# All weighted values of an attention head in one block at the end of the next head, in place of two or three blocks

## The chip, the cores and the metric

The kernel runs on the 8 cores of one Trainium2 chip. Each core takes one of the 8 batch elements and runs the same program on it; the cores exchange nothing. The time is the device time of the slowest core, in microseconds.

## The reference

One layer: gated cross attention, then a gated mixture of experts. Per core x is 256 x 128 and the context 1601 x 128; there are 16 heads of width 64.

```python
def _L0_xattn_ref(inputs_q, inputs_kv, Wq, bq, Wk, bk, Wv, bv, Wo, bo):
    q = jnp.einsum('bsd,dhf->bshf', inputs_q, Wq) + bq
    k = jnp.einsum('bsd,dhf->bshf', inputs_kv, Wk) + bk
    v = jnp.einsum('bsd,dhf->bshf', inputs_kv, Wv) + bv
    q = q / jnp.sqrt(jnp.asarray(DH, q.dtype))
    scores = jnp.einsum('bqhf,bkhf->bhqk', q, k)
    probs = jax.nn.softmax(scores, axis=-1)
    x = jnp.einsum('bhqk,bkhf->bqhf', probs, v)
    out = jnp.einsum('bqhf,hfd->bqd', x, Wo) + bo
    return out
...
x = x + jnp.tanh(g_xattn[0]) * _L0_xattn_ref(_layernorm(x, axis=-1), ctx_1024, ...)
x = x + jnp.tanh(g_ffn[0]) * _L0_ffn_ref(_layernorm(x, axis=-1), ...)
```

`_L0_ffn_ref` is one shared expert and seven routed ones (the best two weighted per token), each `silu(x @ wg) * (x @ wu) @ wd` with 352 hidden columns. The change touches only the `einsum('bhqk,bkhf->bqhf', probs, v)` of the attention.

## The kernel before

The program is written by hand for each engine: one list of instructions each for TensorE, VectorE, ScalarE, GpSimd and the load queue, tied by semaphores. Nothing schedules them; each engine runs its list in order, and a waiting instruction holds everything behind it.

The attention is a loop over the heads n = 0 to 15. In head n TensorE does three things interleaved: the scores of head n, the work that turns the probabilities of head n-1 into weighted values, and preparation for later heads. The steps on TensorE, with their names in the code:

- `score_chunk(n, qt, c)`: scores of the query tile qt (0 or 1, 128 queries each) against chunk c (0 to 3) of the 1601 keys, three products each, into bank c of the score tile S. VectorE takes the maximum of each chunk (`chunk_maximum`), of the row (`row_maximum`) and makes the shift (`exp_shift`); ScalarE then does the exponential of chunks 0 and 1 (part 0) and of 2 and 3 (part 1) of that query tile out of S into `probs`. The chunks of query tile 1 use the same four banks, so `score_chunk(n, 1, 0)` waits for part 0 of the exponential of query tile 0.
- `transpose_probs(n, g)`, g = 0 to 6: turns the probabilities, four tiles at a time (g = 6: the last, 65 wide, of both query tiles), into one of the two banks T; VectorE copies them to `probsT` (`copy_probs`), which frees the bank.
- `weighted_values(n, g)`, g = 0 to 3: for each of 4, 4, 4 and 1 key tiles one product of the values `vs` (64 columns wide) with `probsT` (256 queries) into the bank PV. Even key tiles write partitions 0 to 63 and odd ones 64 to 127, that is the two column halves of TensorE. ScalarE copies PV to `o_sb` (`copy_o`) at the start of the head after.
- `project(n)`: `o_sb` times Wo (stacked twice, so that the two halves add up) into the bank QO, accumulated by VectorE (`accumulate`).
- `values(q, g)`: values of four heads for one or two key tiles, into QO, copied to `vs` by ScalarE (`copy_v`). A table of tickets (`v_tickets`) spreads them: in heads 1 to 13 one of these products stands in the middle of the head, behind `transpose_probs(n - 1, 5)`: two tiles wide, in heads 5, 9 and 13 one.
- `queries(n + 1)`: the queries of the next head times Wk, into QO, made into two parts by ScalarE (`qA_hi`) and VectorE (`qA_lo`). `queries_pair(p)`: the queries of two heads, once in each even head up to 12, into QO.

There is one bank QO for `project`, `values`, `queries`, `queries_pair` and `sum_crow`. The helper `qo_for` makes each of them wait until the result before it has been read out of QO: by VectorE (semaphore `qo_free`) or, for values, by ScalarE (`v_copied`). A transpose waits the same way for one of the two banks T (`t_free`).

In head 1 two tiles of values stand on both sides of the first block of weighted values. In head 3 `sum_crow` stands where an even head has `queries_pair`, and in head 1 `transpose_wk(2)`, which needs a bank T. After head 15 the weighted values of head 15 run alone in one block.

A float32 product of this kind is two records of the trace (the 13 products of a head are 26 records of L1084); a float32 transpose and a product of the split parts are one each.

Of the kernel before, what the change touches and what calls it, by code (L numbers as in the profile page):

```python
# [68 lines left out]
def v_tickets(n):  # L69

    if n == 0:
        return [], [(0, 4)]
    q, place = (n + 2) // QH, (n + 2) % QH
    if place == 3:
        return [], [(q + 1, 0)] if q + 1 < H // QH else []
    if q >= H // QH:
        return [], []
    return [(q, 1 + 2 * place)], [(q, 2 + 2 * place)]
# [58 lines left out]
def build(nc, x, ctx, g_xattn, g_ffn, Wq, bq, Wk, bk, Wv, bv, Wo, bo,  # L137
# [119 lines left out]
    def drains(n, g):  # L257
        return n == H - 1 and g in DRAIN
# [675 lines left out]
    def _(pe):  # L934
# [22 lines left out]
        def transpose_wk(i):  # L957
            bank = bank_for(("wkT", i))
            pe.wait_ge(wk_loaded if i else wk0_loaded, 16)
            j0, m = WKT_GROUPS[i]  # L960
            for j in range(m):
                last = pe.transpose(bank[:, j * P:(j + 1) * P], wk_raw[:, (j0 + j) * P:(j0 + j + 1) * P], ident[:, :])
            last.then_inc(t_full, 1)

        def transpose_ctx(g):
            bank = bank_for(("ctx", g))
            pe.wait_ge(ctx_loaded[g], 16)
            t0, m = CTX_GROUPS[g]
            n = KLAST if g == 3 else P
            for i in range(m):  # L970
                last = pe.transpose(bank[:, i * P:i * P + n], ctx_raw[0:n, t0 + i, :], ident[0:n, 0:n])
            last.then_inc(t_full, 1)
# [18 lines left out]
        def q_dot_bk(i):  # L991

            if i:
                qo_for("c")
            bank = QO if i else PV
            if i == 0:
                pe.wait_ge(qa0_lo, 1)
            h0, h1 = C_HEADS[i]
            w = h1 - h0
            pe.wait_ge(g_step, 3 * i + 3)  # L1000
            pe.wait_ge(t_free, T_AT["bias"] + 1)
            for t in range(QT):
                at = 2 * w * t
                pe.matmul(bank[:, at:at + 2 * w], xnT[:, 0, t * P:(t + 1) * P], G_s[:, :, h0:h1], start=True, stop=False)
                pe.matmul(bank[:, at:at + w], xnT[:, 1, t * P:(t + 1) * P], G_s[:, 0, h0:h1], start=False, stop=False)
                last = pe.matmul(bank[:, at:at + w], ones[:, :], cprod[:, h0:h1], start=False, stop=True)
            last.then_inc(qo_full if i else c0_full, 1)
# [10 lines left out]
        def first_values(g):  # L1018
            pe.wait_ge(wv_split, 1)
            pe.wait_ge(t_free, T_AT[("ctx", V_GROUPS[g][0] // 4)] + 1)  # L1020
            if g in PV_VALUES:
                i = PV_VALUES.index(g)
                if i:
                    pe.wait_ge(ev_free, i)
                else:
                    pe.wait_ge(c0_free, 1)
                value_products(PV, 0, g).then_inc(ev_full, 1)
            else:
                qo_for(("V", 0, g))
                value_products(QO, 0, g).then_inc(qo_full, 1)  # L1030

        def values(q, g):
            qo_for(("V", q, g))
            pe.wait_ge(wv_split, 2 if q else 1)
            value_products(QO, q, g).then_inc(qo_full, 1)

        def score_chunk(n, qt, c):
            at, w, _ = CHUNKS[c]
            u = 2 * n + qt
            ready = {}  # L1040
            if qt == 0 and c == 0:
                if n:
                    pe.wait_ge(qo_free, freed(("qA", n)))
                else:
                    pe.wait_ge(qa0_hi, 1)
                    ready = {2: (qa0_lo, 1)}
            if n == 0 and qt == 0:
                pe.wait_ge(t_free, T_AT[("ctx", c)] + 1)
            if c % 2 == 0 and u:
                pe.wait_ge(exp_done, 2 * (u - 1) + c // 2 + 1)  # L1050
            split3(S[:, c, 0:w], lambda s: qT[:, n % 2, s, qt * P:(qt + 1) * P], lambda m: ctxT[:, m, at:at + w],
                   passes=SCORE_PASSES, ready=ready).then_inc(scores, 1)

        def transpose_probs(n, g):
            bank, signal = (drain_bank(g), d_full) if drains(n, g) else (bank_for(("P", n, g)), t_full)
            tiles = key_tiles(g)
            part = 0 if g in (0, 3) else 1
            u = 2 * n + tiles[-1][0]
            pe.wait_ge(exp_done, 2 * u + part + 1)
            for i, (qt, kt) in enumerate(tiles):  # L1060
                w = min(P, SK - kt * P)
                last = pe.transpose(bank[0:w, i * P:(i + 1) * P], probs[:, (2 * n + qt) % 3, kt * P:kt * P + w], ident[:, :])  # L1062
            last.then_inc(signal, 1)

        def weighted_values(n, g):

            q, a = n // QH, n % QH
            t0, m = CTX_GROUPS[g]
            last = 5 if n == H - 1 and g == 2 else LAST_OF[g]
            if drains(n, last):  # L1070
                pe.wait_ge(d_copied, list(DRAIN).index(last) + 1)
            else:
                pe.wait_ge(t_free, T_AT[("P", n, last)] + 1)
            v = ("V", q, min(2 * g + 1, len(V_GROUPS) - 1))
            if v in STAGED_AT:
                pe.wait_ge(v_copied, STAGED_AT[v] + 1)
            if q == 0:
                pe.wait_ge(ev_free, len(PV_VALUES))
            if g == 0 and n:
                pe.wait_ge(o_ready, n)  # L1080
            for kt in range(t0, t0 + m):
                w = KLAST if kt == KT - 1 else P
                side = kt % 2
                last = pe.matmul(PV[side * DH:(side + 1) * DH, 0:SQ], vs[0:w, q % 2, kt, a, :], probsT[0:w, n % 2, kt, :],  # L1084
                                 start=(kt < 2), stop=(kt >= KT - 2))
            if g == 3:
                last.then_inc(pv_done, 1)

        def project(n):
            qo_for(("o", n))  # L1090
            pe.wait_ge(o_ready, n + 1)
            pe.wait_ge(wo_loaded, 32)
            for t in range(QT):
                last = pe.matmul(QO[:, t * D:(t + 1) * D], o_sb[:, n % 2, t * P:(t + 1) * P], wo2[:, n, :], start=True, stop=True)  # L1094
            last.then_inc(qo_full, 1)
# [33 lines left out]
        for n in range(H):  # L1129
            score_chunk(n, 0, 0)  # L1130
            if n == 0:
                q_dot_bk(0)
                transpose_ctx(3)
            else:
                transpose_probs(n - 1, 3)
            score_chunk(n, 0, 1)
            if n == 2:
                q_dot_bk(1)
            score_chunk(n, 0, 2)
            if n >= 1:  # L1140
                transpose_probs(n - 1, 4)
            score_chunk(n, 0, 3)
            if n == 0:
                first_values(0)
                first_values(1)
                transpose_wk(1)
            else:
                transpose_probs(n - 1, 5)
                for ticket in v_tickets(n - 1)[1]:
                    values(*ticket)  # L1150
                weighted_values(n - 1, 0)
            if n == 1:
                values(0, 5)
            if n >= 2:
                project(n - 2)
            if n >= 1:
                transpose_probs(n - 1, 2)
            score_chunk(n, 1, 0)
            score_chunk(n, 1, 1)
            if n == 0:  # L1160
                first_values(2)
            else:
                transpose_probs(n - 1, 6)
            if n == 1:
                values(0, 6)
            for ticket in v_tickets(n)[0]:
                values(*ticket)
            score_chunk(n, 1, 2)
            score_chunk(n, 1, 3)
            transpose_probs(n, 0)  # L1170
            if n + 1 < H:
                queries(n + 1)
            transpose_probs(n, 1)
            if n == 0:
                first_values(3)
            else:
                weighted_values(n - 1, 1)
                weighted_values(n - 1, 2)
            if n % 2 == 0 and n // 2 + 1 < NP:
                queries_pair(n // 2 + 1)  # L1180
            if n == 3:
                sum_crow()
            if n == 1:
                transpose_wk(2)
            if n >= 1:
                weighted_values(n - 1, 3)
        for g in (3, 4, *DRAIN):
            transpose_probs(H - 1, g)
        project(H - 2)
# [110 lines left out]
```

## Time and profile before

| | |
|---|---|
| median of 3 runs | 277.38 us (277.07 to 278.21) |
| the profiled execution, its own time | 278.07 us |
| its span, core 5, the slowest | 276.3 us |
| spans of the eight cores | 269.5 to 276.3 us |
| mean granted clock of TensorE, core 5 | 0.979 of full speed |
| PE busy | 265.1 us (96%) |
| VectorE, ScalarE, GpSimd busy | 204.4, 114.6, 60.7 us |
| weighted values, PE L1084 | 416 records |

The span begins with some 20 us of loading and set-up; the heads run to about 236 us on the trace, and the experts fill the rest. A PE row of the time line gives the start of a group of matmuls, then its length. Matmuls overlap in the pipeline, so the length of a group reaches a little into the next one: what a group takes is read from its own start to the start of the next. In the busy row the overlaps are in the count of PE too, so 96% is not the share of time in which TensorE gets on with its work at full rate. A bracket such as "[0.39 <-issue]" at a row is idle time of that engine ahead of it and what ended it.

### The profile page before, as it was taken

The numbers are of one execution on the slowest core, as the hardware profiler recorded it, in microseconds if no ns is written. First come the engines' busy times: TensorE is split into PE (matmuls) and PEld (weight loads), VectorE is DVE, ScalarE is ACT, GpSimd is POOL, SyncE is SP. The second block draws the span as 40 slices with busy tenths as digits, with TensorE's granted clock in tenths as the row PEclk, the third lists the DMA queues.
The fourth block names the chain that finished last, engine by engine and source line by source line (L and its number), as shares of the span: only waits on it lengthen the run. The fifth ranks groups of instructions, "written<-read, shape, count | busy, mean of one in ns | idle before, by whom it ended". The sixth has DMA issues, their size and how long they took to land.

```text
span 276.3 us, 5056 instructions; the slowest of 8 cores (269.5 to 276.3 us)
## 1 busy us (share of the span) xinstructions
PE 265.1 (96%) x1835; PEld 214.1 (78%) x1835; DVE 204.4 (74%) x516; ACT 114.6 (41%) x252; POOL 60.7 (22%) x74
## 2 busy tenths in 40 slices
PE   6699999999999899999999999999999999989995
PEld 5498787878786678787878787878787777689994
DVE  2454996868796978686868786868687978539975
ACT  2316452444344334443443344434433443046762
POOL 4278800000099999700000000000000000010000
PEclk9858999999999999999999999999999999999998
DMA  4894000000334243000000000000000000000000
GB/s 103 203 214 80 1 1 2 0 4 0 84 92 139 82 137 98 2 0 2 0 0 4 0 2 0 1 2 0 2 0 1 2 0 2 0 2 0 4 0 19
DMA packets 11655, 8.89 MB, mean 32 GB/s; under 512 B 1566, under 2 KB 11120, under 8 KB 11632
## 3 DMA queue, kind: packets, MB, share of 16 engines
q1 hardware_dynamic: 11312, 8.44, 12.6%
q8 instruction: 15, 0.25, 0.4%
q10 hardware_dynamic: 320, 0.14, 0.3%
q14 instruction: 8, 0.07, 0.1%
HBM read 8.45 MB, written 0.13 MB: 31 GB/s over the span
## 4 chain that ended last, share of the span: by engine, by line
issue 47%; PE 29%; POOL 14%; DMA 4%; SPq 2%; ACT 2%; DVE 1%; POOLq 0%; DVEq 0%
PE S L940 7%; POOL w_spare L404 6%; POOL w_spare L401 4%; PE S L1220 4%; PE PV L1084 4%; DMA ctx_raw<-in_ctx 3%; PE T L1062 3%; PE QO L940 3%; PE T L1220 2%; PE PV L1252 2%; PE QO L1252 1%; POOL w_spare L402 1%; POOL w_spare L405 1%; POOL w_first L404 1%; DMA w_raw<-in_L_ffn_shared_down 1%
## 5 line engine op out<-in xcount | busy, mean ns | idle before, releaser
L940 PE MATMUL S<-ctxT,qT 128*128 128x512 f32 (+2 forms) x384 | 91.9, 369 | 0.1
L662 DVE TENSOR_REDUCE cmax<-S 128x1 f32<-128x512 f32 (+2 forms) x128 | 70.3, 569 | 26.5 <-PE S L940 24.7
L940 PEld LDWEIGHTS S<-ctxT,qT 128*128 128x128 f32 x384 | 62.8, 194 | 12.0 <-issue 5.0
L477 ACT ACTIVATE probs<-S,shift 128x802 f32<-128x802 f32 x64 | 58.9, 926 | 13.7 <-DVE shift L676 13.7
L1062 PE MATMUL T<-ident,probs 128*128 128x128 f32 (+1 forms) x406 | 63.1, 275 | 1.3 <-DVE probsT L657 1.2
L657 DVE COPY probsT<-T 128x512 f32<-128x512 f32 x94 | 62.3, 679 | 0.0
L1084 PE MATMUL PV<-probsT,vs 128*64 128x256 f32 (+1 forms) x416 | 56.9, 388 | 0.0
L1062 PEld LDWEIGHTS T<-ident,probs 128*128 128x128 f32 (+1 forms) x406 | 48.7, 140 | 8.9 <-DVE probsT L657 2.3
L1084 PEld LDWEIGHTS PV<-probsT,vs 128*64 128x64 f32 (+1 forms) x416 | 28.5, 136 | 16.5 <-issue 3.6
L463 ACT ACTIVATE vs<-QO 128x512 f32<-128x512 f32 (+1 forms) x25 | 14.1, 564 | 65.2 <-PE QO L940 65.2
L352 POOL TENSOR_TENSOR rstd<-var_eps,power 128x2 f32<-128x2 f32 x2 | 1.4, 706 | 129.7 <-DVE var_eps L584 129.7
L940 PE MATMUL QO<-wv_s,ctxT 128*128 128x256 f32 (+1 forms) x138 | 22.8, 299 | 0.0
L940 PEld LDWEIGHTS QO<-wv_s,ctxT 128*128 128x128 f32 (+1 forms) x138 | 18.2, 190 | 0.4 <-issue 0.4
L451 ACT ACTIVATE qT<-QO 128x256 fp32r<-128x256 f32 x15 | 5.8, 384 | 29.3 <-PE QO L940 29.3
L404 POOL TENSOR_TENSOR w_spare<-w_raw,w_spare 128x960 fp32r<-128x960 f32 x7 | 15.7, 2237 | 0.5
L697 DVE SCALAR_TENSOR_TENSOR x<-QO,rden,x 128x128 f32<-128x128 f32 x32 | 9.7, 345 | 8.0 <-PE QO L1094 8.0
L1094 PEld LDWEIGHTS QO<-wo,o_sb 128*128 128x128 f32 x64 | 8.3, 190 | 6.5 <-issue 6.5
L477 ACT ACTIVATION_READ_ACCUMULATOR probs<-S,shift 128x1 f32 x64 | 12.9, 201 | 0.0
L401 POOL TENSOR_TENSOR w_spare<-w_raw,ones 128x960 fp32r<-128x960 f32 x7 | 12.5, 1784 | 0.0
L1094 PE MATMUL QO<-wo,o_sb 128*128 128x128 f32 x64 | 11.3, 298 | 0.7 <-ACT o_sb L482 0.7
L401 POOL TENSOR_TENSOR w_first<-w_raw,ones 128x960 fp32r<-128x960 f32 x1 | 1.8, 1786 | 42.2 <-DMA w_raw<-in_L_ffn_shared_down 42.2
L610 DVE SCALAR_TENSOR_TENSOR qp<-QO,bcol,qp 128x256 fp32r<-128x256 f32 x8 | 3.9, 484 | 9.2 <-ACT qp L443 9.2
(159 smaller groups left out, 277.3 us busy)
## 6 DMA issues: line engine op xcount, KB each, us to landing
w_raw<-in_L_ffn_routed_gate SPq DMA_DIRECT2D x7, 176.0 KB, 2.3
w_raw<-in_L_ffn_routed_up SPq DMA_DIRECT2D x7, 176.0 KB, 2.4
wo<-in_L_xattn_Wo SPq DMA_DIRECT2D x2, 512.0 KB, 12.6
w_raw<-in_L_ffn_routed_down SPq DMA_DIRECT2D x14, 64.0 KB, 2.3
ctx_raw<-in_ctx SPq DMA_DIRECT2D x3, 256.0 KB, 8.4
wq_raw<-in_L_xattn_Wq SPq DMA_DIRECT2D x1, 448.0 KB, 9.1
probs<-in_L_xattn_bk SPq DMA_DIRECT2D x1, 448.0 KB, 10.6
wk_raw<-in_L_xattn_Wk SPq DMA_DIRECT2D x1, 448.0 KB, 10.0
```

The source lines that it names most:

```text
L401: pool.tensor_tensor(w[:, 0, full], w_raw[:, k, full], ones[:, 0:1].to_broadcast([P, 2 * HID + 2 * D]), ALU.mult)
L404: pool.tensor_tensor(w[:, 1, full], w_raw[:, k, full], w[:, 0, full].bitcast(F32), ALU.subtract)
L463: act.activation(vs[0:n, q % 2, t0:t0 + m, :, :].rearrange("p t a f -> p (t a f)"), bank[0:n, 0:m * QH * DH], ACT.Copy).then_inc(signal, 1)
L477: act.activation(probs[:, u % 3, at:at + w], S[:, 2 * part:2 * part + 2, :].rearrange("p c n -> p (c n)")[:, 0:w], ACT.Exp, bias=shift[:, ...
L657: dve.tensor_copy(probsT[:, n % 2, kt:kt + 4, qt * P:(qt + 1) * P], bank.rearrange("p (m q) -> p m q", m=4)).then_inc(signal, 1)
L662: dve.tensor_reduce(cmax[:, qt, c:c + 1], S[:, c, 0:CHUNKS[c][2]], AX.X, ALU.max).then_inc(chunk_max, 1)
L697: dve.scalar_tensor_tensor(x1[:, t, :], QO[:, t * D:(t + 1) * D], rden[:, n % 2, t:t + 1], x1[:, t, :], ALU.mult, ALU.add).then_inc(signal, 1)
L940: last = pe.matmul(o, stationary(s), moving(m), start=start and i == 0, stop=stop and i == 2)
L1062: last = pe.transpose(bank[0:w, i * P:(i + 1) * P], probs[:, (2 * n + qt) % 3, kt * P:kt * P + w], ident[:, :])
L1084: last = pe.matmul(PV[side * DH:(side + 1) * DH, 0:SQ], vs[0:w, q % 2, kt, a, :], probsT[0:w, n % 2, kt, :], start=(kt < 2), stop=(kt >= K ...
L1094: last = pe.matmul(QO[:, t * D:(t + 1) * D], o_sb[:, n % 2, t * P:(t + 1) * P], wo2[:, n, :], start=True, stop=True)
L1220: last = pe.matmul(o[0:n, :], expert(e)[:, s, part * HID + at:part * HID + at + n], xnT[:, m, :], start=(i == 0), stop=(i == 2))
```

## The change

`weighted_values(n - 1, 0)` leaves the middle of head n; all four groups, 13 products, run at the end of head n, as the last thing ahead of the scores of head n+1. In even heads to 12 `queries_pair` stood between group 2 and group 3, and now stands ahead of the block; so do `sum_crow` in head 3 and `transpose_wk(2)` in head 1. No instruction is added or taken away, no wait is changed, and the lists of the other engines are as they were. The drain after head 15 is as before.

```diff
@@ -1148,7 +1148,6 @@
                 transpose_probs(n - 1, 5)
                 for ticket in v_tickets(n - 1)[1]:
                     values(*ticket)
-                weighted_values(n - 1, 0)
             if n == 1:
                 values(0, 5)
             if n >= 2:
@@ -1173,9 +1172,6 @@
             transpose_probs(n, 1)
             if n == 0:
                 first_values(3)
-            else:
-                weighted_values(n - 1, 1)
-                weighted_values(n - 1, 2)
             if n % 2 == 0 and n // 2 + 1 < NP:
                 queries_pair(n // 2 + 1)
             if n == 3:
@@ -1183,7 +1179,8 @@
             if n == 1:
                 transpose_wk(2)
             if n >= 1:
-                weighted_values(n - 1, 3)
+                for g in range(4):
+                    weighted_values(n - 1, g)
         for g in (3, 4, *DRAIN):
             transpose_probs(H - 1, g)
         project(H - 2)
```

TensorE's list before, in the middle of head 4 (QO<-wv_s is `values`, PV is `weighted_values`, QO<-wo is `project`, T are transposes, S scores):

```order
L1062 MATMUL T<-ident,probs 128x128 x4
L940 MATMUL QO<-wv_s,ctxT 128x256 x6
L1084 MATMUL PV<-probsT,vs 64x256 x4
L1094 MATMUL QO<-wo,o_sb 128x128 x2
L1062 MATMUL T<-ident,probs 128x128 x4
L940 MATMUL S<-ctxT,qT 128x512 x3
```

The same place in the changed kernel:

```order
L1062 MATMUL T<-ident,probs 128x128 x4
L940 MATMUL QO<-wv_s,ctxT 128x256 x6
L1094 MATMUL QO<-wo,o_sb 128x128 x2
L1062 MATMUL T<-ident,probs 128x128 x4
L940 MATMUL S<-ctxT,qT 128x512 x3
```

`project` now stands right behind `values`, and both write the bank QO.

TensorE's list before, at the end of the even head 4 (QO<-qp is `queries`, QO<-xnT is `queries_pair`):

```order
L940 MATMUL QO<-qp,wkT 128x256 x3
L1062 MATMUL T<-ident,probs 128x128 x4
L1084 MATMUL PV<-probsT,vs 64x256 x8
L940 MATMUL QO<-xnT,wq_s 128x256 x3
L1084 MATMUL PV<-probsT,vs 64x256
L940 MATMUL S<-ctxT,qT 128x512 x3
```

The same place in the changed kernel:

```order
L940 MATMUL QO<-qp,wkT 128x256 x3
L1062 MATMUL T<-ident,probs 128x128 x4
L940 MATMUL QO<-xnT,wq_s 128x256 x3
L1084 MATMUL PV<-probsT,vs 64x256 x13
L940 MATMUL S<-ctxT,qT 128x512 x3
```

Between `queries` and `queries_pair`, which both write QO, four transposes are left.

## Rows read from the trace of the kernel before

**Rows 1.** The page: busy time of the engines, granted clock in 40 slices.

```profile
PE 265.1 (96%) x1835; PEld 214.1 (78%) x1835; DVE 204.4 (74%) x516; ACT 114.6 (41%) x252; POOL 60.7 (22%) x74
...
PEclk9858999999999999999999999999999999999998
```

**Rows 2.** Waits of PE: who waited for whom, us in total, times, longest.

```profile
PE T L1062 <- DVE probsT L657: 1.2, 2, 1.0
```

**Rows 3.** Time line, PE, middle of head 8: start us, us, engine, line, what.

```profile
132.31 0.95 PE L940 MATMUL QO<-wv_s,ctxT 128*128 128x256 f32 x6
...
133.19 1.08 PE L1084 MATMUL PV<-probsT,vs 128*64 128x256 f32 x8
...
134.21 0.71 PE L1094 MATMUL QO<-wo,o_sb 128*128 128x128 f32 x4
...
134.75 0.60 PE L1062 MATMUL T<-ident,probs 128*128 128x128 f32 x4
...
135.11 1.34 PE L940 MATMUL S<-ctxT,qT 128*128 128x512 f32 x6
```

**Rows 4.** Time line, VectorE and ScalarE in the middle of head 8.

```profile
133.03 0.68 DVE L657 COPY probsT<-T 128x512 f32<-128x512 f32 x1
...
133.30 0.60 ACT L463 ACTIVATE vs<-QO 128x512 f32<-128x512 f32 x1 [4.06 <-PE QO L940]
...
134.60 0.20 ACT L477 ACTIVATION_READ_ACCUMULATOR probs<-S,shift 128x1 f32 x1
```

**Rows 5.** Time line, end of the even head 8.

```profile
139.38 0.66 PE L1062 MATMUL T<-ident,probs 128*128 128x128 f32 x4
...
139.90 0.42 DVE L619 TENSOR_TENSOR qT<-QO,qT 128x256 fp32r<-128x256 f32 x1 [0.24 <-ACT qT L451]
...
139.97 1.95 PE L1084 MATMUL PV<-probsT,vs 128*64 128x256 f32 x16
...
141.84 0.62 PE L940 MATMUL QO<-xnT,wq_s 128*128 128x256 f32 x3
...
142.39 0.65 PE L1084 MATMUL PV<-probsT,vs 65*64 65x256 f32 x2
...
142.97 0.96 PE L940 MATMUL S<-ctxT,qT 128*128 128x512 f32 x3
```

**Rows 6.** Time line, middle and end of the odd head 9.

```profile
147.15 0.38 ACT L463 ACTIVATE vs<-QO 65x256 f32<-65x256 f32 x1 [3.00 <-PE QO L940]
...
148.06 0.71 PE L1094 MATMUL QO<-wo,o_sb 128*128 128x128 f32 x4
...
148.24 0.20 ACT L477 ACTIVATION_READ_ACCUMULATOR probs<-S,shift 128x1 f32 x1
...
148.96 1.35 PE L940 MATMUL S<-ctxT,qT 128*128 128x512 f32 x6
...
153.13 2.37 PE L1084 MATMUL PV<-probsT,vs 128*64 128x256 f32 x18
...
155.43 0.98 PE L940 MATMUL S<-ctxT,qT 128*128 128x512 f32 x3
```

**Rows 7.** Time line, the weighted values of head 15, in one block, and behind.

```profile
236.31 3.24 PE L1084 MATMUL PV<-probsT,vs 128*64 128x256 f32 x26
...
239.58 0.38 ACT L482 ACTIVATE o_sb<-PV 128x256 f32<-128x256 f32 x1 [5.24 <-PE PV L1084]
...
240.21 0.68 PE L1094 MATMUL QO<-wo,o_sb 128*128 128x128 f32 x4 [0.67 <-ACT o_sb L482]
```

**Rows 8.** Time line, head 5: a transpose that waited for its bank T.

```profile
90.99 0.67 DVE L657 COPY probsT<-T 128x512 f32<-128x512 f32 x1
...
91.71 0.42 PEld L1062 LDWEIGHTS T<-ident,probs 128*128 128x128 f32 x4 [1.21 <-DVE probsT L657]
```

**Rows 9.** Time line, end of head 1: the last transposes and VectorE's copies.

```profile
39.91 0.66 PE L1062 MATMUL T<-ident,probs 128*128 128x128 f32 x4
...
40.77 1.28 DVE L657 COPY probsT<-T 128x512 f32<-128x512 f32 x2
```

## The prediction

> **What bounds the kernel now.** I read the busy row first [rows 1]: PE 96%, the next engine, VectorE, 74%. PE's own waits come second: in all 16 heads the largest entry is 1.2 us for a bank T [rows 2]. So in the heads TensorE never stands still for long, and a head lasts as long as TensorE's list. But that busy row says only that nothing is late, not by how much. Since the change moves work inside that list, what decides is how close behind each moved block its releaser was. That is read from the time line, start to start.
>
> In the middle of head 8 [rows 3] the list is: values 132.31, weighted values 133.19, project 134.21, transposes 134.75, scores of query tile 1 at 135.11. The block of 8 records takes 134.21 - 133.19 = 1.02 us. Under it two other things happen [rows 4]. ScalarE copies the values out of QO from 133.30 to 133.90, and project needs QO: it began 0.31 us after that copy. And the exponential's last row (the accumulator read) ends at 134.80; the scores at 135.11 overwrite the bank that it reads: 0.31 us again. Both margins are far under the 1.02 us that the change takes out here.
>
> At the end of head 8 [rows 5] four transposes start at 139.38, VectorE's last reading of the next head's queries out of QO ends at 139.90 + 0.42 = 140.32, and queries_pair, which needs QO, comes at 141.84: a margin of 1.5 us, all of it the 16 records of weighted values between.
>
> **What the change costs at the middle of a head.** 1.02 us of work goes. In its place project waits for ScalarE's copy, which hangs on the end of values, which doesn't move. The time from ScalarE's end to PE's start: the only project that waited for ScalarE started at 240.21, 0.25 us after the copy's end at 239.58 + 0.38 = 239.96 [rows 7]; a transpose that waited for VectorE loaded its weights at 91.71, 0.05 us after 90.99 + 0.67 = 91.66 [rows 8]. So project starts at 133.95 to 134.15, scores 0.90 us later (135.11 - 134.21) at 134.85 to 135.05. The exponential alone allows 134.80 + 0.05 = 134.85. Its start isn't changed either: it hangs on the scores ahead of it, and ScalarE does the copy first. The bank T for the transposes is free at 133.71 [rows 4], so it doesn't bind. Of 1.02 us only 0.06 to 0.26 us is gained; I take 0.16, the middle, since the two rows are of unlike kinds. Ten heads are like this (1 to 4, 6 to 8, 10 to 12): 1.6 us.
>
> In heads 5, 9 and 13 the values are one tile and the copy ends at 147.15 + 0.38 = 147.53; project came at 148.06, the exponential ended at 148.44, scores came at 148.96 [rows 6]. Project can start at 147.58 to 147.78, scores at 148.49 (exponential) to 148.68: gain 0.28 to 0.47, I take 0.37, times 3 = 1.1 us. Heads 14 and 15 have no such values; the exponential binds them as it does the others, and I give them the 0.2 us that it leaves in head 8 (bounds 0 and 0.5): 0.4 us. Middle, together: 3.1 us gained, of 15 x 1.02 = 15.3 us taken out.
>
> **What it costs at the end of a head.** The one block of 26 records is in the trace: 3.24 us long [rows 7]. Groups reach 0.07 us into the next (2.37 us long, but 155.43 - 153.13 = 2.30 to the next start [rows 6]), so 3.17 us.
>
> Odd heads 5 to 13, and 14 and 15, which have no pair: 3.17 in place of 2.30 = +0.87 us each, times 7 = 6.1 us.
>
> Even heads 2 to 12: before, from the last transposes to the next scores 142.97 - 139.38 = 3.59 us [rows 5]. After: queries_pair follows the transposes, and TensorE could issue it after 0.36 us (135.11 - 134.75 [rows 3]), but QO is freed at 140.32 + 0.05, so 0.99 us behind the transposes' start. Then 0.55 us for the pair (142.39 - 141.84) and 3.17: 4.71 us, +1.12. Head 3 has sum_crow in that place, waiting for the same reader: taken as the same. Seven times 1.12 = 7.8 us.
>
> Head 1: transpose_wk needs the bank whose copy is the first of two in 40.77 + 1.28, thus done at about 41.41 [rows 9]; it starts at 41.46, 1.55 us behind the transposes at 39.91, then as much as a pair, 0.55 us, and 3.17: 5.3 us, against the 3.59 of an even head: +1.7 us.
>
> End, together: 6.1 + 7.8 + 1.7 = 15.6 us lost. Behind it nothing takes it back: the scores of the next head waited for nothing there (ScalarE and VectorE are done earlier relative to them, which is margin at a place that had it). The copies of PV to o_sb come at the next head's start and are needed only in its middle. VectorE's and ScalarE's lists are unchanged, and a head's own chain scores, maximum, exponential is started by TensorE and only shifts with it. No DMA is issued in the heads but the experts' weights, which aren't needed before the attention ends; I cost them at nothing.
>
> **The sum.** 15.6 - 3.1 = +12.5 us. The profiled execution took 278.07 us: 290.6. Its time stands 0.7 us above the median of the runs, 277.38, so by the median 289.9 us; I say 290.0.
>
> **The rivals.**
> *Fewer blocks, no new waits (faster).* TensorE's list alone gets shorter. A block of 8 records takes 1.02 us and one of 16 takes 141.84 - 139.97 = 1.87 [rows 3, 5]: 0.106 us a record, and 0.17 us for the block itself; the last product alone, 2 records, takes 142.97 - 142.39 = 0.58. If neither wait came, an odd head would save 1.02 - 0.87 = 0.15 us, and an even one 1.02 - (0.36 + 0.55 + 3.17 - 3.59) = 0.53 us; 7 and 8 of them make 5.3 us: 272.1 us. For it speaks that these prices are measured; against it that both margins would have to be over 1 us and are 0.31. The Trainium skill, "TensorEngine Tiling (Array Packing)", Key Properties, says that changing the tiling mode drains TensorE, so that fewer changes between whole-array and column-half work should pay. By that rule this is the outcome; the 0.17 us agrees with it in kind, but is small beside the waits.
>
> *Only one of the two covers was one.* If the middle waits as I say but queries_pair finds QO free, the even heads lose 0.49 in place of 1.12, 8 times 0.63 = 5.0 us less: 285.0 us. If the end is as I say but the middle doesn't wait (the copy's or the exponential's release comes 0.8 us sooner than their rows show), 15.3 - 3.1 = 12.2 us come back: 277.7 us, no change. Nothing in the rows speaks for the second.
>
> *A colder TensorE (slower still).* It now stands 0.7 to 0.9 us in the middle of every head and 0.6 in the end of the even ones. The clock row reads 9 throughout the heads [rows 1]. If one of its slices (276.3 / 40 = 6.9 us) fell to half rate, its work would take up to 3.5 us more: 293.5 us. Before, the only lower digits stand in the start of the span, where TensorE waits for loads of microseconds; the new waits are shorter. The Trainium skill, "TensorE: Matmul & The Clock Gate", The HAM clock gate, has the activity of TensorE release its clock and idleness take it back; whether idleness as short as this counts, no row here shows.
>
> **How the numbers follow.** The forecast 0.70, its own range 287.5 to 292.5 (the middle gain 1.5 us either way, the waits at the end 1). Rival 1: 0.06. Only the middle waits: 0.09. Only the end waits: 0.04. Colder: 0.11. The range of 284.5 to 293.5 takes in all but the faster, the unchanged and the worst of the colder cases. Faster by over 0.5% (what a measurement of this kernel tells from no change): 0.06; within 0.5%: 0.04; slower: 0.90.
>
> **What would show it.** In the changed kernel's time line project has "<-ACT vs" as what ended PE's idle time, 0.7 to 0.9 us in each of ten heads, and scores begin 0.05 to 0.25 us after the exponential's accumulator read. queries_pair waits for VectorE's qT about 0.6 us in even heads; the L1084 groups read x26 with about 3.2 us. A head's length grows by about 0.7 us if odd and 1.0 if even. It is wrong if project follows values within 0.9 us in most heads, if the 26 records take other than 3.1 to 3.3 us, or if a digit of the clock row in the heads falls below 9.

## The result and the profile after

| | before | changed |
|---|---|---|
| median | 277.79 us (277.07 to 278.27, 4 runs) | 292.14 us (291.65 to 292.9, 4 runs) |
| ratio | | 1.0496, 95% interval 1.0419 to 1.0573 |
| the profiled execution | 278.07 us | 291.65 us |
| its span, slowest core | 276.3 us (core 5) | 289.9 us (core 7) |
| spans of the cores | 269.5 to 276.3 us | 282.5 to 289.9 us |
| mean of all cores' spans, several runs | 273.23 us (22 runs) | 286.06 us (3 runs) |

The forecast was 290.0 us, within 284.5 to 293.5; as a ratio that is 1.0455, inside the interval measured. The last line is the finer scale: a run's time is that of its slowest core, and the cores differ by up to 7 us from the loads and set-up at the start. By the mean of the cores the change costs +12.8 us (with three runs of the changed kernel, known to about 0.8); +12.5 was forecast. Finer still are the heads alone: from the first scores of head 1 to the block behind head 15, mean of the eight cores, the two profiled executions take 207.71 and 219.34 us, +11.6. (The mean and the ratio are of executions in which the two dies agree, while in the changed kernel's profiled one a die is longer at a lower clock; the head lengths used below are the same on the other die's cores.)

The page after, busy time and clock, to be read against [rows 1]:

```profile
PE 264.1 (91%) x1835; PEld 217.4 (75%) x1835; DVE 204.2 (70%) x516; ACT 115.3 (40%) x252; POOL 60.6 (21%) x74
...
PEclk9958999999999999999999999999999999999999
```

No engine works longer, but for 0.7 us of ScalarE's; every share is lower because the span is longer. The clock reads 9 from head 1 on, as before. The low digits at the start, 5 and 8 in both rows, lie over head 0: on the slowest core of either kernel the granted clock is 0.5 (the 1.2 GHz level) there for 10.2 us, and that head's middle takes 9.05 us, where cores at full clock have as little as 5.7. PE's waits after, against [rows 2] (who waited for whom, us in total, times, longest):

```profile
PE QO L1094 <- issue: 8.1, 12, 0.7
PE T L1062 <- DVE probsT L657: 3.2, 4, 1.0
...
PE QO L940 <- DVE qT L619: 2.1, 6, 0.3
```

`project` (L1094) now waits in twelve heads, `queries_pair` in six. Middle of head 8 after (start us, us, engine, line), against [rows 3] and [rows 4]:

```profile
140.30 0.95 PE L940 MATMUL QO<-wv_s,ctxT 128*128 128x256 f32 x6
...
141.29 0.60 ACT L463 ACTIVATE vs<-QO 128x512 f32<-128x512 f32 x1 [4.04 <-PE QO L940]
...
141.99 0.68 PE L1094 MATMUL QO<-wo,o_sb 128*128 128x128 f32 x4 [0.73 <-issue]
142.51 0.60 PE L1062 MATMUL T<-ident,probs 128*128 128x128 f32 x4
142.60 0.20 ACT L477 ACTIVATION_READ_ACCUMULATOR probs<-S,shift 128x1 f32 x1
...
142.86 1.35 PE L940 MATMUL S<-ctxT,qT 128*128 128x512 f32 x6
```

ScalarE's copy still begins 0.99 us after the start of `values`; the copy ends at 141.89 and project starts 0.10 us later. The exponential's accumulator read ends at 142.80 and scores start 0.06 us later. From values to these scores are 2.56 us, before 2.80: of 1.02 us taken out, 0.24 is gained. The trace gives no releaser for `project` ("<-issue" stands where the profile shows none); the copy's end just ahead of it, and the filler experiment below, say what it was.

End of head 8 after, against [rows 5], and the block of the odd head 7, against [rows 6]:

```profile
147.14 0.66 PE L1062 MATMUL T<-ident,probs 128*128 128x128 f32 x4
...
147.67 0.42 DVE L619 TENSOR_TENSOR qT<-QO,qT 128x256 fp32r<-128x256 f32 x1 [0.24 <-ACT qT L451]
...
148.15 0.62 PE L940 MATMUL QO<-xnT,wq_s 128*128 128x256 f32 x3 [0.34 <-DVE qT L619]
...
148.70 3.24 PE L1084 MATMUL PV<-probsT,vs 128*64 128x256 f32 x26
...
151.87 0.98 PE L940 MATMUL S<-ctxT,qT 128*128 128x512 f32 x3
```

```profile
133.59 3.24 PE L1084 MATMUL PV<-probsT,vs 128*64 128x256 f32 x26
...
136.75 0.53 PEld L940 LDWEIGHTS S<-ctxT,qT 128*128 128x128 f32 x3 [0.39 <-issue]
```

QO is free at 148.09 and the pair starts at 148.15, 1.01 us behind the transposes. From the transposes to the next scores are 4.73 us, forecast 4.71, before 3.59. A block of 26 records takes 3.16 to 3.17 us.

By head (before, in heads that nothing disturbed, and after): the middles, from a head's first scores to those of query tile 1, are 6.36 and 6.11 us with wide values, 6.00 and 5.55 with narrow ones, 5.64 and 5.47 in heads 14 and 15. The ends, from there to the next head's first scores, are 7.88 and 9.03 us in even heads, 7.77 and 8.90 in head 3, 7.16 and 8.05 in heads 7 and 11, 6.47 and 7.35 in 5, 9, 13 and 14. (The middles of heads 1 and 2 are longer in both kernels, 6.85 and 7.23 us before, 6.61 and 6.99 after: the same gain.)

### The profile page after: what moved, and what is told of

Its sections match the earlier page's. It is cut to its first block, busy times and chain, and to the rows that moved or that the text cites. A ratio compares the mean times of both kernels' runs of the same rounds, so it can differ in the third digit from the quotient of the medians.

```text
span 289.9 us, 5056 instructions; the slowest of 8 cores (282.5 to 289.9 us)
## 1 busy us (share of the span) xinstructions
PE 264.1 (91%) x1835; PEld 217.4 (75%) x1835; DVE 204.2 (70%) x516; ACT 115.3 (40%) x252; POOL 60.6 (21%) x74
## 4 chain that ended last, share of the span: by engine, by line
issue 49%; PE 28%; POOL 13%; DMA 4%; SPq 2%; ACT 1%; DVE 1%; POOLq 0%; DVEq 0%
PE S L940 7%; POOL w_spare L404 5%; POOL w_spare L401 4%; PE S L1217 4%; DMA ctx_raw<-in_ctx 4%; PE T L1062 3%; PE QO L940 3%; PE PV L1084 2%; PE T L1217 2%; PE PV L1249 1%; PE QO L1249 1%; POOL w_spare L402 1%; POOL w_spare L405 1%; PE PV L940 1%; DMA w_raw<-in_L_ffn_shared_down 1%
## 5 line engine op out<-in xcount | busy, mean ns | idle before, releaser
L940 PEld LDWEIGHTS S<-ctxT,qT 128*128 128x128 f32 x384 | 62.8, 194 | 12.3 <-issue 5.4
L1084 PE MATMUL PV<-probsT,vs 128*64 128x256 f32 (+1 forms) x416 | 51.8, 383 | 0.0
L1084 PEld LDWEIGHTS PV<-probsT,vs 128*64 128x64 f32 (+1 forms) x416 | 30.5, 137 | 16.4 <-issue 1.2
L1094 PE MATMUL QO<-wo,o_sb 128*128 128x128 f32 x64 | 10.7, 290 | 8.8 <-issue 8.1
L482 ACT ACTIVATE o_sb<-PV 128x256 f32<-128x256 f32 x16 | 6.1, 384 | 28.8 <-PE PV L1084 28.8
L1094 PEld LDWEIGHTS QO<-wo,o_sb 128*128 128x128 f32 x64 | 8.3, 190 | 11.5 <-issue 11.5
L401 POOL TENSOR_TENSOR w_spare<-w_raw,ones 128x960 fp32r<-128x960 f32 x7 | 12.5, 1785 | 0.0
(159 smaller groups left out, 277.4 us busy)
```

What stands on the lines that cost most here:

```text
L401: pool.tensor_tensor(w[:, 0, full], w_raw[:, k, full], ones[:, 0:1].to_broadcast([P, 2 * HID + 2 * D]), ALU.mult)
L940: last = pe.matmul(o, stationary(s), moving(m), start=start and i == 0, stop=stop and i == 2)
```

## The experiments

Eleven kernels ran. "Mean of the cores" is the mean span of all eight cores, as in the table above; the kernel before ran beside them in each of the three groups, at 273.23, 273.65 and 274.52 us, so means of different groups compare only to about 1 us.

**The middle alone.** Only the first four products go to the end; `queries_pair` ("the pair") stays between the last blocks.

```diff
-                weighted_values(n - 1, 0)
 ...
             else:
+                weighted_values(n - 1, 0)
                 weighted_values(n - 1, 1)
                 weighted_values(n - 1, 2)
```

> The kernel before, with the first four products moved from the middle of a head to its end, and queries_pair left between the last two blocks as before. My theory (the block in the middle was the cover of two releases): the middle is 0.24 us shorter in wide heads and 0.43 in narrow ones as in the changed kernel, the end 8 records x 0.106 = 0.85 us longer in every head: 15 x 0.85 - 3.9 = +8.9 us, about 286.7. Rival (the loss sits in the end: queries_pair waiting for QO and the long block): near 279, since that wait isn't there.

Measured 288.4 us, ratio 1.0354 (1.0319 to 1.0389), mean of the cores +9.6 us, where +8.9 was expected. Most of the loss comes with the four products that left the middle: the rival's 279 is out.

**The end alone.** The pair goes ahead of one block of nine products, the four stay in the middle.

```diff
-            else:
-                weighted_values(n - 1, 1)
-                weighted_values(n - 1, 2)
             if n % 2 == 0 and n // 2 + 1 < NP:
                 queries_pair(n // 2 + 1)
 ...
             if n >= 1:
-                weighted_values(n - 1, 3)
+                for g in (1, 2, 3):
+                    weighted_values(n - 1, g)
```

> The kernel before, with queries_pair (sum_crow, transpose_wk) moved ahead of the block of the last nine products, and the first four left in the middle. My theory: the end of an even head becomes 0.99 + 0.55 + 2.30 = 3.84 us from the last transposes to the next scores in place of 3.59, +0.25 in seven heads and +0.8 in head 1: +2.6 us, about 280.4. Rival (two blocks made one pays whatever stands ahead): 0.3 us less in each of eight heads, about 275.5.

Measured 281.38 us, ratio 1.0119 (1.0087 to 1.0151), mean of the cores +3.0 us. End of head 8 on its time line:

```profile
141.27 0.66 PE L1062 MATMUL T<-ident,probs 128*128 128x128 f32 x4
142.27 0.62 PE L940 MATMUL QO<-xnT,wq_s 128*128 128x256 f32 x3 [0.34 <-DVE qT L619]
142.82 2.38 PE L1084 MATMUL PV<-probsT,vs 128*64 128x256 f32 x18
145.13 0.96 PE L940 MATMUL S<-ctxT,qT 128*128 128x512 f32 x3
```

3.86 us, forecast 3.84. With fewer blocks than before this kernel is slower. The two halves add up: 9.6 + 3.0 = 12.6 of the change's 12.8 us. Added up from the heads that GpSimd doesn't disturb (see below) they are 9.0 + 2.8 = 11.8 us, and the change 11.7.

**Filling the wait.** In both kernels, in heads 2 to 15, ahead of the place of the four products (the wait keeps the filler from writing into PV before ScalarE has copied it):

```diff
+                pe.wait_ge(o_ready, n - 1)
+                for _ in range(6):
+                    pe.transpose(PV[:, 2 * P:3 * P], ident[:, :], ident[:, :])
```

> The changed kernel, with six transposes of the identity (about 0.7 us of TensorE's work, into the unused half of the bank PV, read by nobody) ahead of project in heads 2 to 15: where the four products were. My theory (TensorE waits there for ScalarE's reading of QO and for the exponential): the work fits into the wait, 0 to 1.5 us more in all, 292 to 293.5. Rival (TensorE's own work bounds the changed kernel too, a longer block or switches of mode being the cost): 14 x 0.7 = 9.8 us more, about 302.

> The control: the same six transposes in the kernel before, between values and the first four products. My theory (there TensorE's own work binds, the two releases come 0.3 us early): nearly all of it is paid, 14 x 0.7 = 9.8 us, about 287.8. Rival (the middle of a head was waiting before too): under 3 us more.

Changed kernel with the filler: 292.03 us, mean of the cores 286.10 against 286.06 without. Kernel before with it: 288.72 us, ratio 1.0394 (1.034 to 1.0447), mean +9.4 us. The same six transposes cost nothing in the one and 0.66 us a head (7.02 against 6.36) in the other. In the changed kernel's head 8:

```profile
138.83 0.95 PE L940 MATMUL QO<-wv_s,ctxT 128*128 128x256 f32 x6
139.63 0.82 PE L1156 MATMUL PV<-ident 128*128 128x128 f32 x6
140.52 0.68 PE L1094 MATMUL QO<-wo,o_sb 128*128 128x128 f32 x4
141.04 0.60 PE L1062 MATMUL T<-ident,probs 128*128 128x128 f32 x4
141.40 1.37 PE L940 MATMUL S<-ctxT,qT 128*128 128x512 f32 x6
```

From `values` to scores are 2.57 us with the filler, 2.56 without. This shows that TensorE waits there, and that in the kernel before it didn't. It also puts out the rival that a longer block, or the change between whole-array and column-half work, is what the changed kernel pays for in the middle: by that rival the filler would have given about 302 us.

**Which release binds.** `transpose_probs(n - 1, 2)` goes ahead of `project(n - 2)` in the changed kernel.

```diff
-            if n >= 2:
-                project(n - 2)
             if n >= 1:
                 transpose_probs(n - 1, 2)
+            if n >= 2:
+                project(n - 2)
```

> The changed kernel with transpose_probs(n - 1, 2) ahead of project(n - 2), so that the transposes lie under the wait for ScalarE's reading of QO. My theory: scores begin 0.06 us after the exponential's accumulator read already, so that the exponential is the binding one of the two and nothing is gained: within 1 us of the changed kernel, 291 to 293. Rival (the wait for QO binds): 0.36 us less in ten heads, about 288.5.

Measured 295.29 us, ratio 1.0619 (1.0549 to 1.0689): slower than either expected. Head 8 is as my theory had it: `values` to scores 2.55 us, scores 0.06 us behind the accumulator read. What I had missed is the bank T in front. In the narrow head 9 the swapped transposes wait for VectorE's copy, and project now queues behind them:

```profile
155.39 0.59 PE L940 MATMUL QO<-wv_s,ctxT 128*65 128x256 f32 x3
...
156.87 0.66 PE L1062 MATMUL T<-ident,probs 128*128 128x128 f32 x4 [0.88 <-DVE probsT L657]
...
157.11 0.20 ACT L477 ACTIVATION_READ_ACCUMULATOR probs<-S,shift 128x1 f32 x1
...
157.36 0.61 PE L1094 MATMUL QO<-wo,o_sb 128*128 128x128 f32 x4
157.70 1.13 PEld L940 LDWEIGHTS S<-ctxT,qT 128*128 128x128 f32 x6
```

Scores come 0.39 us after the accumulator read. The middle is 5.89 in place of 5.55 us in heads 9 and 13, and 5.88 in place of 5.47 in heads 14 and 15. The rest, some 2 us by the mean of the cores, is in heads 5 and 6, of which below. In wide heads the exponential binds: project's wait for QO ends early enough to lie within it.

**The pair behind the block.** Three kernels. In the changed kernel the block of four groups, `range(4)`, moves ahead of the pair. In the kernel before the last nine products do, and the first four stay in the middle:

```diff
-            else:
-                weighted_values(n - 1, 1)
-                weighted_values(n - 1, 2)
+            if n >= 1:
+                for g in (1, 2, 3):
+                    weighted_values(n - 1, g)
             if n % 2 == 0 and n // 2 + 1 < NP:
                 queries_pair(n // 2 + 1)
 ...
-            if n >= 1:
-                weighted_values(n - 1, 3)
```

The third is the second with ScalarE's list changed too:

```diff
+            exponential(n, 1, 1)
             if n % 2 == 0 and n // 2 + 1 < NP:
                 qp_hi(n // 2 + 1)
-            exponential(n, 1, 1)
```

> The changed kernel with queries_pair (sum_crow, transpose_wk) behind the block of 13 products, so that QO is free when the pair comes. My theory (the wait for QO is the second part of the loss): an even head's end is 4.22 us from the last transposes to the next scores in place of 4.73, 7 x 0.5 and some 1.2 in head 1: 4.7 us less, about 287.4. Rival (that wait costs nothing beyond the block): 0.1 us a head, about 291.5.

> The kernel before, with queries_pair (sum_crow, transpose_wk) moved behind the block of the last nine products, the first four left in the middle; ScalarE's list unchanged. My theory: one block fewer and no wait for QO: the end of an even head is 0.59 + 2.30 + 0.40 = 3.29 us in place of 3.59. But ScalarE takes the pair ahead of the second part of the exponential, which then ends about 0.4 us later and holds scores chunk 2 of the next head by some 0.1 to 0.3 us: -0.3 + 0.2 in six to eight heads, about 277. Rival (that lateness costs nothing): 275.5.

> As the kernel with the pair behind the block, and ScalarE reads the pair after the second part of the exponential, not ahead of it. My theory: the end of an even head is 3.29 us in place of 3.59 and nothing waits: 8 x 0.3 = 2.4 us less than before, about 275.4. Rival (the edges of a block cost nothing, or the pair's late reading out of QO holds VectorE at the next head's start): same as before, 277.8.

The changed kernel with the pair last: 286.43 us, ratio 1.0311 (1.0245 to 1.0377), mean of the cores 4.0 us under the changed one (4.7 were expected; its ends give 4.8, and some middles take back 0.05 to 0.08). Its head 8 ends in 4.21 us, forecast 4.22:

```profile
144.10 0.66 PE L1062 MATMUL T<-ident,probs 128*128 128x128 f32 x4
144.69 3.24 PE L1084 MATMUL PV<-probsT,vs 128*64 128x256 f32 x26
147.86 0.62 PE L940 MATMUL QO<-xnT,wq_s 128*128 128x256 f32 x3
148.31 0.86 PE L940 MATMUL S<-ctxT,qT 128*128 128x512 f32 x3
```

The other two gained less than I expected: 277.48 us, ratio 0.9966 (0.9941 to 0.9991), and 277.4 us, 0.9979 (0.995 to 1.0009). Their even heads do end in 7.65 us in place of 7.88. With ScalarE's list unchanged the middles of the heads after are up to 0.08 us longer, which the second of them avoids (6.25 for 6.35 in head 3). But the second pays in head 1: its middle is at least 7.40 us on every core, where the first and the kernel before have 6.85. And in heads 5 to 7 the middles read 7.40, 6.94 and 7.85 us on core 0 of the second, in place of some 6.0, 6.3 and 6.25.

**GpSimd and VectorE.** Such long middles are in the changed kernel too: middles of 7.01 and 7.29 us in heads 4 and 6 on core 7, and none so long on core 4. The time line there:

```profile
107.71 1.78 POOL L401 TENSOR_TENSOR w_spare<-w_raw,ones 128x960 fp32r<-128x960 f32 x1
107.84 1.68 DVE L680 TENSOR_TENSOR dsum<-den 128x2 f32<-128x2 f32 x1
...
109.81 0.68 DVE L657 COPY probsT<-T 128x512 f32<-128x512 f32 x1
...
110.54 0.42 PEld L1062 LDWEIGHTS T<-ident,probs 128*128 128x128 f32 x4 [1.20 <-DVE probsT L657]
```

The sum of the softmax denominators (`dsum`), four numbers a partition and 0.15 us elsewhere, takes 1.68 and ends when GpSimd's operation does (109.52 and 109.49), which splits the experts' weights into two parts; TensorE then waits for bank T. In the swapped kernel it is `rden`, their reciprocals times the gate: 2.15 us, ending at 96.87, GpSimd's at 96.85. The kernel before has it too, in head 5, just ahead of the late copy of [rows 8]:

```profile
88.43 2.24 POOL L404 TENSOR_TENSOR w_spare<-w_raw,w_spare 128x960 fp32r<-128x960 f32 x1
88.96 1.73 DVE L680 TENSOR_TENSOR dsum<-den 128x2 f32<-128x2 f32 x1
```

The Trainium skill, "GPSIMD Engine Reference", Specifications, says that GpSimd's SBUF interfaces are shared with VectorE, and contended by VectorE's operations with two SBUF inputs or in a 2-port mode. dsum is of the first kind and the two-column rden may be of the second, so the test gives the one a single source and the other one column at a time. It also moves the gate, `den_gate(n - 2)`, from behind `row_maximum(n, 0)` to the start of head n (not in this cut):

```diff
-            dve.tensor_tensor(dsum[:, n % 2, :], den[:, n % 2, :, 0], den[:, n % 2, :, 1], ALU.add).then_inc(den_step, 1)
+            dve.tensor_reduce(dsum[:, n % 2, :], den[:, n % 2, :, :], AX.X, ALU.add).then_inc(den_step, 1)
 ...
-            dve.tensor_scalar(rden[:, n % 2, :], drec[:, n % 2, :], tg[:, 0:1], None, ALU.mult).then_inc(rden_ready, 1)
+            for t in range(QT):
+                last = dve.tensor_scalar(rden[:, n % 2, t:t + 1], drec[:, n % 2, t:t + 1], tg[:, 0:1], None, ALU.mult)
+            last.then_inc(rden_ready, 1)
```

> The kernel before, with VectorE's two small operations on SBUF changed: the sum of the two denominators by a reduction with one source, and the gate in two operations of one column, at the head's start. Theory (while GpSimd splits the experts' weights, heads 4 to 7, these two are stretched from 0.15 to 0.22 us to as much as 2.1, and TensorE then waits for bank T): no stretched one is left, heads 4 to 7 have middles of 6.35 us (6.0 if narrow), 1 to 2 us less than before, about 276.5. Rival (any operation of VectorE that falls there is stretched, or the stretch is hidden): the same time as before.

> The changed kernel with the same two edits. Theory: the difference to the kernel before with the same edits is that of the undisturbed heads, +12.3 us (ends +1.15 in seven heads, +0.88 in seven, about +1.3 in head 1, middles -0.24 to -0.43 and the drain), so about 289 if that one is at 276.5; the rest of the changed kernel's excess over the forecast (292.1 against 290) was GpSimd's. Rival (the excess has another source): 292 still.

> The kernel before with queries_pair behind the block of nine products, read by ScalarE after the exponential, and the two edits on VectorE. Theory: the 2.3 us that the undisturbed heads of that kernel gained (0.23 in seven ends, 0.1 in some middles) were eaten by two or three stretched operations, and now show: about 2.3 us under the kernel before with the two edits, 274 to 275, faster than the kernel before by 1 to 1.3%. Rival (no such gain): as the kernel before with the two edits.

The kernel before so edited, the start of head 5 on its time line, amid GpSimd's splitting:

```profile
88.43 1.79 POOL L401 TENSOR_TENSOR w_spare<-w_raw,ones 128x960 fp32r<-128x960 f32 x1
88.82 0.32 DVE L689 TENSOR_SCALAR rden<-drec,tg 128x1 f32<-128x1 f32 x2
90.00 0.15 DVE L680 TENSOR_REDUCE dsum<-den 128x2 f32<-128x4 f32 x1
```

Nothing is stretched; its heads 4 to 7 have middles of 6.39, 6.05, 6.33 and 6.35 us on all eight cores. Measured 278.32 us beside 279.27, ratio 0.9945 (0.9905 to 0.9984), mean of the cores -1.8 us, at the upper end of the 1 to 2 us expected; in the traces 0.7 us of it is in head 1, where GpSimd works as well, and 1.3 in heads 4 to 7. In that trace, over its eight cores, 32 of the sums and 48 of the one-column gates run beside an operation of GpSimd, and none takes over 0.15 and 0.21 us; in the kernel before 19 of 29 sums and 8 of 19 gates beside one are stretched past 0.5 us. So both agree with the rule, and moving the gate isn't what saves it from being stretched. How the 1.8 us divide among the edits wasn't told apart.

The changed kernel so edited: 288.93 us, mean 284.25, that is 11.5 us above the kernel before with the same edits, where 12.3 was expected. Its wide middles are 6.08 to 6.16 us from head 3 on. It would be easy to call the other 1.3 of the change's 12.8 us GpSimd's, but the traces don't bear that out. Taken over heads 1 and 4 to 7, by the mean of the cores, the middles of the kernel before lose 2.0 us to it (33.99 against 31.97 edited), and those of the changed kernel 2.0 as well (32.47 against 30.48). The heads alone differ by 11.6 us without the edits and by 11.7 with them. The 1.3 is a difference of means of three to nine runs, with a standard error of 0.6, and a granted clock outside the heads is in it too: in the profiled execution of this edited kernel it reads 0.81 on four cores for some 26 us of the experts' stage, which there takes 42.6 us in place of 40.0.

The pair behind the block with these edits: 276.07 us beside 279.27, ratio 0.9887 (0.9829 to 0.9945): the 1.1% is as expected, though 274 to 275 us was said. It beats both kernels. Of its 3.1 us by the mean of the cores 1.8 are the edits on VectorE; the 1.3 left for the pair's place has a standard error of 0.6, so by the runs alone it is hardly clear of nothing. Its heads do show it: heads 1 to 15 take 1.7 us less than in the kernel before with the edits (0.24 in each of six even ends, 0.32 in those of heads 1 and 3, some 0.2 in the middles, less the 0.5 that head 1's middle is longer).

## Why the prediction was right, and where it was off

**The bound and the two margins.** Right. TensorE's list bound the kernel before, with 0.3 us to spare at both releases in the middle: the filler costs 9.4 us there and nothing in the changed kernel.

**The middle.** The mechanism is right, the term was too small. Forecast 0.16 us gained in wide heads, 0.37 in narrow ones, 0.2 in heads 14 and 15; measured 0.25, 0.45 and 0.17. I had put scores between 0.06 and 0.26 us earlier for two latencies; ScalarE's release took 0.10 us, near the 0.05 of VectorE [rows 8] and not the 0.25 of the copy to o_sb [rows 7]. The sum took the middle between the two. In all, 2.5 + 1.4 + 0.3 = 4.2 us in place of 3.1.

**The end.** Right to the size. Odd +0.88 (forecast 0.87), even +1.15 (1.12), head 3 +1.13 (1.12). In head 1 the last transposes start at 40.77 and the next scores at 46.13 after, 5.36 us, and 3.62 before: +1.74 (forecast 1.7). In head 15, +0.73 (0.87), since the block covers some of what the drain waited for (the eight transposes behind it take 0.93 us in place of 1.09). Sum 15.9 us, forecast 15.6.

**The sum.** 15.9 - 4.2 = 11.7 us where nothing disturbs, forecast 12.5; the pair of edited kernels says 11.5 by the mean of the cores and 11.7 by its heads. The miss of 0.8 is the middle's 1.1, less 0.3 at the ends. That the mean of the cores reads 12.8, so near the forecast, is in part luck. In the profiled executions the mean spans differ by 12.7 us, of which 11.6 are in heads 1 to 15; the other 1.0 lies ahead of head 1, in loads, set-up and head 0, which vary from core to core and from run to run and which the change doesn't touch.

**What the sum left out.** I said that VectorE's list only shifts with TensorE's. In heads 1 and 4 to 7 it doesn't: where dsum and rden fall against GpSimd's operations decides up to 1.7 us a head. That it did no harm to the forecast is luck: both kernels lose 2.0 us to it, and a kernel whose operations fall otherwise loses more, as the one with the pair behind the block and ScalarE's list changed did (3.6 us against its edited form). The profile had it: the one wait for a bank T that I quoted [rows 2, 8] was such a case (7.22 us for the middle of head 5 on core 5, in place of 6.05), and I used it for its latency and didn't ask what had made the copy late.

**The rivals.** Fewer blocks: the price of a block's edge is real (7.88 to 7.65 us when two blocks are made one and nothing waits), and too small. Only one cover: the two halves, 9.6 and 3.0 us, were both there. Colder: no digit of the clock row fell from head 1 on, and idleness of 0.7 us in each head was no matter here; its premise was misread in two places, since the row of before has low digits over head 0 too, and in its last slice. Of the things to look for, three read otherwise: project's wait has no releaser named; that of queries_pair reads 0.34 us and not 0.6, since the transposes ahead of it count as busy for 0.66 of the 1.01 us; and heads grew by 0.64 us (7 and 11), 0.42 (5, 9 and 13) and 0.9 (even ones), where 0.7 and 1.0 stood.

## What to carry to other kernels

Before a block is moved out of the list of the engine that binds, note which releases of other engines lie beneath it and by how much each is early: in this kernel moving it paid only as far as the smallest of these margins, some 0.25 of 1.02 us, and a bare "no waits" says nothing of them. A bank that several steps share in turn makes steps that were apart wait for one another as soon as they are neighbours. Where a cover is suspected, put harmless work of the same length in its place: if it costs nothing, the engine was waiting.

## What the runs showed of the hardware that was not expected

Two small operations of VectorE on SBUF, 0.15 and 0.22 us alone, took up to 2.22 and 2.25 us while GpSimd worked through 128 x 960 operations of 1.8 to 2.2 us (and up to 1.8 us beside its 64 x 1024 ones of 1.9). In the traces of all these kernels every one of them that took over 0.4 us ended within 0.04 us of the end of an operation of GpSimd. With one source, and with one column, they never took over 0.15 and 0.21 us beside GpSimd.
